# Image 1's attention: the chunks that ScalarE, VectorE and TensorE take, and in which order

### What is the reference?

```python
t = _to_tokens(x)                       # (2, 2304, 128)
t = t + _L1_attn_ref(_ln_t(t), w_qkv, w_out, b_out)
t = t + _L1_ffn_ref(_ln_t(t), router_w, router_b, expert_w, expert_b)

def _L1_attn_ref(x, w_qkv, w_out, b_out):   # h = 8, d = 128
    q, k, v = (to_heads(a) for a in jnp.split(x @ w_qkv, 3, axis=-1))
    scores = jnp.einsum('bhid,bhjd->bhij', q, k) * d ** (-0.5)
    A = jax.nn.softmax(scores, axis=-1)
    z = jnp.einsum('bhij,bhjd->bhid', A, v)
    return z.transpose(0, 2, 1, 3).reshape(B, N, h * d) @ w_out + b_out
```

### Which lines change?

Chunks 1 and 2 lie in two neighbouring PSUM banks and ScalarE takes them in one float32 exponential of 1024 columns, the first of a unit's four jobs; VectorE casts that result to float16 instead of a second exponential. The other three chunks keep two exponentials. The six banks become a fixed pair and a ring of four. TensorE runs all of a unit's weighted sum after chunk 0 and then chunks 1 to 4 in a row. VectorE copies q and z. The float32 ring has four places of 1024 columns instead of 512, and `z` and `x2` take the place of `xres`, which is free by then.

```diff
+BANK = 512
...
-KEYS = [(lo, min(lo + 512, L)) for lo in range(0, L, 512)]
-NK = len(KEYS)
-ORDER = [0, 4, 1, 2, 3]
+NK = (L + BANK - 1) // BANK
+JOBS = [(1, 2), (4,), (0,), (3,)]
+NJ = len(JOBS)
...
-def score_banks():
-
-    banks = list(range(SBANKS))
-    for k in range(SBANKS, NU * NK):
-        n, e = divmod(k - SBANKS, NK)
-        banks.append(banks[n * NK + ORDER[e]])
-    return banks
-
-
-SCORE_BANKS = score_banks()
+def score_ring():
+
+    free = [(b, 0) for b in range(2, SBANKS)]
+    banks, needs = [], []
+    for n in range(NU):
+        single = [free.pop(0) for _ in range(3)]
+        pair = (n - 1) * NJ + 1 if n else 0
+        at = [single[0], (0, pair), (1, pair), single[1], single[2]]
+        banks += [b for b, _ in at]
+        needs += [x for _, x in at]
+        free += [(at[job[0]][0], n * NJ + e + 1) for e, job in enumerate(JOBS) if len(job) == 1]
+    return banks, needs
+
+
+SCORE_BANKS, SCORE_NEEDS = score_ring()
...
-    p32 = m.sb("p_rows", [P, PX, 512])
+    p32 = m.sb("p_rows", [P, PX, 2 * BANK])
...
-    z = m.sb("z1", [P, 2, W])
+    z = xres[:, 0:2 * W].rearrange("p (r q) -> p r q", r=2)
...
-    x2 = m.sb("x2_groups", [P, 2, TC, P])
+    x2 = xres[:, 2 * W:4 * W].rearrange("p (a r c) -> p a r c", a=2, r=TC)
...
-                sp.wait_ge(exp_hi, NK * n + NK)
+                sp.wait_ge(cast_in, n + 1)
+                sp.wait_ge(exp_hi, (NJ - 1) * (n + 1))
                 sp.dma_start_transpose(pT_hi[:, F % 2, :, at], p_hi[:, n % PH, :]).then_inc(pT_hi_in[i], 16)
-                sp.wait_ge(lo_in, NK * n + NK)
+                sp.wait_ge(lo_in, NJ * n + NJ)
...
-                if k >= SBANKS:
-                    pe.wait_ge(exp_in, k - SBANKS + 1)
+                if SCORE_NEEDS[k]:
+                    pe.wait_ge(exp_in, SCORE_NEEDS[k])
...
                 weighted_sum(n, 0, 3)
-                if n < NU:
-                    scores(n, 1)
-                weighted_sum(n, 3, 4)
-                if n < NU:
-                    scores(n, 2)
-                weighted_sum(n, 4, 5)
                 if i == 2 and has_group(T):
                     logits(T - 1)
+                weighted_sum(n, 3, 6)
                 if n < NU:
-                    scores(n, 3)
-                weighted_sum(n, 5, 6)
-                if n < NU:
-                    scores(n, 4)
+                    for c in range(1, NK):
+                        scores(n, c)
...
-            def take_q(F):
-
-                act.wait_ge(q_ps, F + 1)
-                nc.scalar.copy(q_hi[:, F % 2, :], misc[:, 0:W]).then_inc(qh_in, 1)
-
-            def take_z(F):
-
-                act.wait_ge(pv_done, F + 1)
-                if F >= 2:
-                    act.wait_ge(o_ps, F - 1)
-                nc.scalar.copy(z[:, F % 2, :], pvps[:, 0:W]).then_inc(z_in, 1)
...
-            take_q(0)
-            take_q(1)
-            for n in range(NU + 4):
+            for n in range(NU):
                 T, i = divmod(n, TC)
-                F = (n - BEHIND - 1) // TC
                 if n == 24:
                     act.wait_ge(route.less_top, 1)
                     nc.scalar.activation(route.ex, route.ex, ACT.Exp).then_inc(route.exp, 1)
-                for e in range(NK):
-                    c, k = ORDER[e], NK * n + e
-                    if n < NU:
-                        lo, hi = KEYS[c]
-                        src = sps[:, SCORE_BANKS[NK * n + c], 0:hi - lo]
-                        if e == 0:
-                            act.wait_ge(mneg_in, n + 1)
-                        if e == 0 and n >= PH:
-                            act.wait_ge(pT_hi_in[i], 16 * T)
-                        if k >= PX:
-                            act.wait_ge(lo_in, k - PX + 1)
-                        nc.scalar.activation(p_hi[:, n % PH, lo:hi], src, ACT.Exp, scale=head(T),
+                act.wait_ge(mneg_in, n + 1)
+                if n >= PH:
+                    act.wait_ge(pT_hi_in[i], 16 * T)
+                for e, job in enumerate(JOBS):
+                    k = NJ * n + e
+                    lo, hi, bank = KEYS[job[0]][0], KEYS[job[-1]][1], SCORE_BANKS[NK * n + job[0]]
+                    to_hi, to_32 = p_hi[:, n % PH, lo:hi], p32[:, k % PX, 0:hi - lo]
+                    if len(job) == 2:
+                        src = sps[:, bank:bank + 2, :].rearrange("p a c -> p (a c)")
+                    else:
+                        src = sps[:, bank, 0:hi - lo]
+                    if k >= PX:
+                        act.wait_ge(lo_in, k - PX + 1)
+                    if e:
+                        nc.scalar.activation(to_hi, src, ACT.Exp, scale=head(T),
                                              bias=mneg[:, n % 2:n % 2 + 1]).then_inc(exp_hi, 1)
-                    if e == NK - 1 and i == 0 and 0 <= F < NF:
-                        take_z(F)
-                    if n < NU:
-                        nc.scalar.activation(p32[:, k % PX, 0:hi - lo], src, ACT.Exp, scale=head(T),
-                                             bias=mneg[:, n % 2:n % 2 + 1]).then_inc(exp_in, 1)
-                    if e == 0 and i == 2 and T + 2 < NF:
-                        take_q(T + 2)
+                    nc.scalar.activation(to_32, src, ACT.Exp, scale=head(T),
+                                         bias=mneg[:, n % 2:n % 2 + 1]).then_inc(exp_in, 1)
...
-            def low_q(F):
-
+            def take_q(F):
+
+                v.wait_ge(q_ps, F + 1)
+                nc.vector.tensor_copy(q_hi[:, F % 2, :], misc[:, 0:W]).then_inc(qh_in, 1)
                 v.wait_ge(qh_in, F + 1)
                 nc.vector.tensor_tensor(q_lo[:, F % 2, :], misc[:, 0:W], q_hi[:, F % 2, :],
                                         ALU.subtract).then_inc(ql_in, 1)
+
+            def take_z(F):
+
+                v.wait_ge(pv_done, F + 1)
+                if F >= 2:
+                    v.wait_ge(o_ps, F - 1)
+                nc.vector.tensor_copy(z[:, F % 2, :], pvps[:, 0:W]).then_inc(z_in, 1)
+
+            def cast_p(n):
+
+                k = NJ * n
+                v.wait_ge(exp_in, k + 1)
+                if n >= PH:
+                    v.wait_ge(pT_hi_in[n % TC], 16 * (n // TC))
+                    v.wait_ge(lo_in, NJ * (n - PH + 1))
+                nc.vector.tensor_copy(p_hi[:, n % PH, BANK:3 * BANK], p32[:, k % PX, :]).then_inc(cast_in, 1)
...
-            low_q(0)
+            take_q(0)
             for n in range(NU + 6):
                 T, i = divmod(n, TC)
+                F, part = divmod(n - BEHIND, TC)
                 chunk_max(n, 0)
-                chunk_max(n, 1)
                 if i == 0 and T + 1 < NF:
-                    low_q(T + 1)
+                    take_q(T + 1)
                 if i == 1 and has_group(T):
                     take_x2(T - 1)
                 if i == 2 and 0 <= T - 2 < NF:
                     add_output(T - 2)
                     if T - 2 >= (H - 1) * NC:
                         statistics(T - 2)
-                chunk_max(n, 2)
                 if i == 0 and has_group(T):
                     shift_x2(T - 1)
+                if i == 2 and has_group(T):
+                    take_logits(T - 1)
+                if 0 < n <= NU:
+                    cast_p(n - 1)
                 if n == 22:
                     v.wait_ge(lg_in, NQ)
                 if 22 <= n < 30:
                     route.step(v, 2 * (n - 22))
                     route.step(v, 2 * (n - 22) + 1)
-                chunk_max(n, 3)
-                if i == 2 and has_group(T):
-                    take_logits(T - 1)
-                chunk_max(n, 4)
+                if part == TC - 1 and 0 <= F < NF:
+                    take_z(F)
+                for c in range(1, NK):
+                    chunk_max(n, c)
                 whole_max(n)
...
-                for e in range(NK):
-                    lo, hi = KEYS[ORDER[e]]
-                    k = NK * n + e
+                for e, job in enumerate(JOBS):
+                    lo, hi = KEYS[job[0]][0], KEYS[job[-1]][1]
+                    k = NJ * n + e
                     if e == 0 and n >= PH:
                         pool.wait_ge(pT_lo_in[i], 16 * T)
+                    if e == 0:
+                        pool.wait_ge(cast_in, n + 1)
                     pool.wait_ge(exp_in, k + 1)
                     nc.gpsimd.tensor_tensor(p_lo[n % PH][:, lo:hi], p32[:, k % PX, 0:hi - lo], p_hi[:, n % PH, lo:hi],
                                             ALU.subtract).then_inc(lo_in, 1)
```

More of the change, by code:

```diff
@@ L58 @@
 SCALE = float(P) ** -0.5
-BANK = 512
 class Mem:
@@ L660, in step @@
             nc.vector.tensor_tensor(self.wgt, self.ex, self.denb, ALU.mult).then_inc(self.weight, 1)
-def score_banks():
-    banks = list(range(SBANKS))
-    for k in range(SBANKS, NU * NK):
-        n, e = divmod(k - SBANKS, NK)
-        banks.append(banks[n * NK + ORDER[e]])
-    return banks
-SCORE_BANKS = score_banks()
+def score_ring():
[10 more added lines that the diff above has]
+SCORE_BANKS, SCORE_NEEDS = score_ring()
```

(9 more changed lines are left out.)

### Where does the old version spend its time?

One profiled execution on the slowest core, in us unless ns is written; L12 is line 12 of the kernel. 1 busy time (PEld: TensorE's weight loads), 2 busy tenths in 40 slices (PEclk: granted clock), 3 DMA queues, 4 the chain that ended last, 5 costly groups with the idle time before them and its releaser, 6 DMA issues. The chain is left out here.

```text
span 2997.1 us, 46935 instructions
## 1 busy us (share of the span) xinstructions
PE 2639.9 (88%) x14542; PEld 1361.2 (45%) x14542; DVE 2294.9 (77%) x4346; ACT 2423.0 (81%) x4785; POOL 2371.8 (79%) x2077
## 2 busy tenths in 40 slices
PE   3477777779999999999999997888999999999979
PEld 2122222345555555555555554444444444444444
DVE  6599999978989999999999985656555555555546
ACT  3454545459999999999999987888999999999966
POOL 1299999959999999999999986667777777777747
PEclk7799999989999999999999999999999999999989
DMA  2466666435555555555555552888999999999960
GB/s 81 113 170 163 159 162 162 132 98 133 130 132 133 128 136 130 132 134 136 129 136 129 127 127 52 154 155 160 164 170 164 170 164 169 164 168 165 167 111 32
DMA packets 744749, 414.96 MB, mean 138 GB/s; under 512 B 689841, under 2 KB 701105, under 8 KB 743986
## 3 DMA queue, kind: packets, MB, share of 16 engines
q1 hardware_dynamic: 744498, 411.96, 64.5%
HBM read 234.93 MB, written 5.90 MB: 80 GB/s over the span
## 5 line engine op out<-in xcount | busy, mean ns | idle before, releaser
L1615 DVE TENSOR_REDUCE max_parts<-s_ps 128x1 f32<-128x512 f32 (+1 forms) x720 | 455.5, 636 | 434.2 <-PE s_ps L1481 419.0
L1289 POOL TENSOR_TENSOR p_lo<-p,p_hi 128x768 f16<-128x768 f32 x432 | 710.6, 1645 | 97.1 <-ACT p L1106 96.7
L1762 POOL TENSOR_TENSOR u<-p_rows,xt 128x512 f16<-128x512 f32 (+1 forms) x480 | 503.6, 1057 | 157.1 <-ACT p_rows L1601 157.0
L1596 ACT ACTIVATE xt<-s_ps,max_neg,escale 128x512 f16<-128x512 f32 (+1 forms) x720 | 544.1, 756 | 93.3 <-DVE max_neg L1625 90.5
L1105 ACT ACTIVATE p_hi<-s_ps,escale 128x384 f16<-128x384 f32 x864 | 512.6, 593 | 67.6 <-PE s_ps L887 56.2
L1601 ACT ACTIVATE p_rows<-s_ps,max_neg,escale 128x512 f32<-128x512 f32 (+1 forms) x720 | 544.8, 757 | 0.0
L1177 DVE TENSOR_REDUCE max_parts<-max_ps 128x1 f32<-128x384 f32 x864 | 467.6, 546 | 96.4 <-PE max_ps L901 78.8
L1106 ACT ACTIVATE p<-s_ps,escale 128x384 f32<-128x384 f32 x864 | 512.4, 593 | 0.0
L1271 POOL TENSOR_TENSOR ch<-h,xt 128x384 f32<-128x384 f32 x384 | 384.2, 1001 | 4.5 <-issue 4.3
L596 POOL TENSOR_TENSOR ch<-h,c_sb 128x512 f32<-128x512 f32 (+1 forms) x320 | 362.1, 1162 | 5.8 <-DVE h L570 5.6
L1762 POOL TENSOR_TENSOR ur<-p_rows,xt 128x512 f16<-128x512 f32 (+1 forms) x240 | 254.0, 1059 | 136.9 <-ACT p_rows L1601 133.7
(11 more groups left out here) (281 smaller groups left out, 5265.5 us busy)
## 6 DMA issues: line engine op xcount, KB each, us to landing
rows<-rows_dram SPq DMA_DIRECT2D x384, 384.0 KB, 5.1
dx_rows<-rows_dram SPq DMA_DIRECT2D x256, 256.0 KB, 4.1
dx_rows<-rows_dram SPq DMA_DIRECT2D x64, 128.0 KB, 2.9
xin<-in_xin SPq DMA_DIRECT2D x1, 2304.0 KB
xres<-in_xin SPq DMA_DIRECT2D x2, 1152.0 KB, 7.0
pT_hi<-xt SPq DMA_TRANSPOSE x144, 4.8
out<-out_sb SPq DMA_DIRECT2D x8, 256.0 KB, 2.0
wqkvT<-in_wqkvT SPq DMA_DIRECT2D x1, 1536.0 KB, 6.5
```

The lines of the kernel that those rows point to most:

```text
L1289: nc.gpsimd.tensor_tensor(p_lo[:, n % PR], p32[:, n % PR], p_hi[:, n % PR], ALU.subtract).then_inc(lo_in, 1)
L1596: nc.scalar.activation(p_hi[:, n % PH, lo:hi], src, ACT.Exp, scale=head(T), bias=mneg[:, n % 2:n % 2 + 1]).then_inc(exp_hi, 1)
L1615: nc.vector.tensor_reduce(mxp[:, n % 2, c:c + 1], sps[:, SCORE_BANKS[k], 0:hi - lo], AX.X, ALU.max).then_inc(mx_part, 1)
L1762: nc.gpsimd.tensor_tensor(p_lo[n % PH][:, lo:hi], p32[:, k % PX, 0:hi - lo], p_hi[:, n % PH, lo:hi], ALU.subtract).then_inc(lo_in, 1)
```

### How long did it take before?

| what | value |
|---|---|
| time, median of 3 runs | 2997.41 us (2996.11 to 2998.05) |
| the profiled execution's own time | 2998.9 us |
| its span | 2997.1 us |
| TensorE busy | 2639.9 us (88%) |
| VectorE busy | 2294.9 us (77%) |
| ScalarE busy | 2423.0 us (81%) |
| GpSimd busy | 2371.8 us (79%) |
| mean granted TensorE clock | 0.974 |

### What happened to the run time?

Faster: a run takes 3.8% less time than it did.

| kernel | time, median | ratio to the kernel before, 95% interval |
|---|---|---|
| before | 2997.73 us (2996.11 to 2998.38) | |
| changed | 2882.06 us (2881.08 to 2885.54) | 0.9617 (0.96 to 0.9634) |

115.7 us less, 3.8% faster. The profiled execution's span is 2879.6 us, at a mean granted clock of 0.975.

The account below looks back on a forecast made before the run. ScalarE bounds the kernel before at 7.25 us a unit and TensorE after at 6.5 us; 144 units x 0.75 us = 108 us less gives 2889 us, range 2862 to 2932.

Parts of the forecast that it names:

- ScalarE sets the pace before and falls to about 4.7 us a unit: ScalarE's exponentials and copies: 7.57 us of exponential lines set the 7.25 us unit; ten exponentials become seven, leaving 4.7 us.
- TensorE becomes the limit at 6.3 to 6.6 us a unit, 6.5 likely, so 144 x 0.75 = 108 us: TensorE's matmuls: 0.22 us per 512 columns gives 6.3 us a unit, busy share 0.91 gives 6.6; 6.5 taken, 108 us saved.
- VectorE's cast costs about 1.1 us, priced by its reductions of 512 columns: VectorE's added cast of 1024 columns: about 1.1 us from the 636 ns reduction, raising VectorE from 4.1 to about 5.5 us.
- The waits on banks pass unnoticed because the weighted sum stands between chunk 0 and chunks 1 to 4: TensorE's waits on PSUM banks: hidden by the 3 us weighted sum, as the pair's exponential ends some 2 us after the scores.
- Once ScalarE lies below TensorE's time it no longer matters: ScalarE against TensorE: at an estimated 4.7 us a unit, ScalarE stops being the limit.
- The rival of a DMA ceiling at a share of 0.95: DMA transfers: share 0.95 is a true ceiling, unit stays at 6.9 us, kernel ends near 2945 us; no separate chance given.
- The way to slower: the cast stands behind a running GpSimd instruction and GpSimd behind the cast: VectorE's SBUF copies and GpSimd wait for each other: GpSimd 7.5 us a unit, kernel 3033 us; chance of slower 0.07.

### Why was the prediction right, and where it missed?

The forecast was 2889 us in a range of 2862 to 2932, with 0.90 for faster; 2882.06 us was measured. The main cause is ScalarE's lighter load: with the kernel otherwise as changed but all of ScalarE's exponentials and copies put back, it took 3017.57 us (ratio 1.0054 to the kernel before, the changed kernel 0.9617), and with ScalarE's work kept light but TensorE's old order put back 2885.23 us (0.9611). ScalarE was busy 6.62 us of a 7.24 us unit before (a unit is one tile of 128 queries against 2304 keys) and 4.79 us of 6.45 after.

- *ScalarE sets the pace before and falls to about 4.7 us a unit.* Measured 4.79 us. Right.
- *TensorE becomes the limit at 6.3 to 6.6 us a unit, 6.5 likely, so 144 x 0.75 = 108 us.* Measured 6.45 us a unit with TensorE busy 98% of the time, 144 x 0.80 = 115 us. Right, the saving a little short. The 6.3 is better than its working: twelve matmuls of 512 columns at 0.22 us, three of 256 at 0.11 and eighteen of 384 at 0.165 come to 5.9 us, and what is missing, the projection of q and the output, was not named. TensorE was busy 6.33 us a unit.
- *VectorE's cast costs about 1.1 us, priced by its reductions of 512 columns.* A term mis-sized: 0.70 us mean for 1024 columns. The reductions read PSUM and the cast runs from SBUF to SBUF. The Trainium skill, "VectorE: DVE Perf Modes", section "The perf-mode tier table", states that a float32 copy within SBUF runs at twice the base rate while reductions and float32 operands in PSUM do not. The trace agrees with that, since a 1024-column cast took 0.70 us and a 512-column reduction 0.69. In the end VectorE was busy 4.94 us a unit, not 5.5, and GpSimd 4.99, not 5.3. Neither was the limit, so the errors cost nothing in the sum.
- *The waits on banks pass unnoticed because the weighted sum stands between chunk 0 and chunks 1 to 4.* The waits did shrink (TensorE waited 10.4 us of 800 for exponentials, 70.3 before), but the reason was wrong. With that order alone undone, so that only half of the sum (1.5 us) stands in front of chunk 1, the kernel took 2885.23 us, the same, and TensorE waited 2.4 us for exponentials; with that order alone in the kernel before it took 3064.48 us, 2.1% slower (by estimate a third of that is the clock's, 0.98 granted against 1.00). This is the step that failed: the order by itself is no help. That the time came out near the forecast all the same is luck as far as this step goes.
- *Once ScalarE lies below TensorE's time it no longer matters* was taken as given in that step. It does matter: with only the pair's high part back on ScalarE, which was then busy 5.89 us a unit, the kernel took 2940.33 us and a unit 6.83. TensorE waited 45.8 us of 800 for exponentials and ScalarE 109.9 us for maxima. ScalarE can't start a unit before its maximum, and TensorE can't begin a chunk before a bank is free, so each engine's work partly stands in series with the other's. With the cast kept but the copies and the merging undone (5.25 us) it took 2917.44 us. So the cast alone did not reach TensorE's limit, though a part of this last loss may be that run's own: its copy of q held up the cast, and ScalarE waited 33.2 us of 800 for GpSimd. Which wait of the loop costs how much is not settled either: with the high part on ScalarE and chunk 0 moved behind the weighted sum, TensorE's wait for exponentials gave way to 40.9 us of waits for the transposes, and the time was 2943.01 us.
- *The rival of a DMA ceiling at a share of 0.95.* Wrong: the share rose to 1.04 and the rate from 163 to 184 GB/s over the 800 us, with TensorE waiting 3.3 us for landings.
- *The way to slower: the cast stands behind a running GpSimd instruction and GpSimd behind the cast.* It did not come, but the wait itself exists: from 1900 to 2700 us the changed kernel's casts have a median of 685 ns, and the four of them that took 1.08 or 1.09 us all started while GpSimd was still subtracting and ended 0.54 or 0.55 us after it had finished. They are rare because GpSimd's first job of a unit waits for the cast, so GpSimd is mostly idle when the cast runs; its 184.6 us of such waits held no compute engine up.

### What carries over to other kernels?

An engine whose busy time lies below the limit is not yet harmless when it stands in a loop with the limiting one: add its time to what must happen between its last and its next first instruction, over as many units as the buffers reach, and compare that with the limit. Before giving one engine's work to another, ask what runs beside it by then: here the engine that holds the cast up was nearly always waiting for it. An order of instructions that does nothing in one balance of engines can cost 2% in another, so it is to be tried again after each change of the balance.

### What did the hardware show besides?

The same VectorE instruction, a shift of 127 float32 columns from SBUF to SBUF, had a median of 1131 ns in the kernel before, where it ran beside GpSimd's subtractions, and 340 ns in the changed one, where GpSimd stood still for the cast:

```profile
L1666 DVE TENSOR_SCALAR xres<-t,ln_mv,rstd x18: 334/340/348, 1861.7 to 1965.2; 128x127 f32<-128x127 f32 x18
```

The Trainium skill, "GPSIMD Engine Reference", section "Specifications", says that GpSimd shares its SBUF interfaces with VectorE and contends with its two-port modes. The two medians agree with that, though here the output tensor's place changed too. The cast of the changed kernel shows it with nothing else changed: its median is 685 ns, but beside a running subtraction of GpSimd it took 1.08 us, and 0.55 us of them came after GpSimd's end at 1930.47 us:

```profile
1925.49 4.98 POOL L1768 TENSOR_TENSOR ur<-p_rows,xt 128x1024 f16<-128x1024 f32 x4 [2.13 <-DVE xt L1633]
1929.94 1.08 DVE L1633 CAST xt<-p_rows 128x1024 f16<-128x1024 f32 x1 [0.21 <-ACT p_rows L1586]
```

In the kernel with only the cast kept off ScalarE, a cast that started at 1911.25 us took 1.59 us and also ended 0.55 us after GpSimd, which had run until 1912.29. So in these traces the cast waits for the running instruction and is not merely slowed.

The DMA share is not bounded by 1: it read 1.04 over 800 us and 1.07 over 200, at 184 and 187 GB/s. A share near 0.95 therefore did not mean that the transposes were at their limit.

One exponential over two banks of PSUM took 1204 ns, and one over a single bank 795; started back to back the single ones cost 0.66 us each, and the pair 1.10 (2300.71 after 2299.61), so merging saved about 0.2 us a unit.
